# Second attention: another order of the jobs in a step, turns and value products one step older

### What does this kernel compute?

```python
def _L1_xattn_ref(x, context, mask, Wq, Wkv, Wout, bout):   # 16 heads of 64, D = 128
    k, v = jnp.split(context @ Wkv, 2, axis=-1)
    q = x @ Wq
    q, k, v = (_split_heads(q), _split_heads(k), _split_heads(v))
    dots = jnp.einsum('bhnd,bhmd->bhnm', q, k) * SCALE
    dots = dots - (1.0 - mask.astype(jnp.float32))[:, None, :, None] * MASK_NEG
    attn = jax.nn.softmax(dots, axis=-1)
    out = jnp.einsum('bhnm,bhmd->bhnd', attn, v)
    ...
    return out @ Wout + bout
...
x = x + _L0_xattn_ref(_layernorm(x), ctx, ctx, mask, ...)
x = x + _L0_ffn_ref(_layernorm(x), ...)
x = x + _L1_xattn_ref(_layernorm(x), ctx, mask, ...)
x = x + _L1_ffn_ref(_layernorm(x), ...)
```

### What was edited?

The three older kinds of work keep their code; what changes is the list of jobs and the buffers it needs. In a step, pv is now that of s-3 and the turns are those of s-2, both between the two halves of scores; k, q and v come behind the second half. There is one step more. The weights have six slots (three units) for four, the keys' and queries' rings go from four to three, the three last early value projections stand in steps 1 and 2 (before: 2, 4 and 6), and q is made one step later.

```diff
-K_RING = 4
+K_RING = 3
...
-    SLOTS, BANKS, QPAIRS = 4, 4, 4
+    SLOTS, BANKS, QPAIRS = 6, 4, 3
...
-    STEPS = UNITS + 2
+    STEPS = UNITS + 3
     extra = {s: [] for s in range(STEPS)}
     v_left = [("v", 0, 1, t) for t in range(V_EARLY + 3, NT)]
     for n, j in enumerate(v_left):
-        extra[2 + 2 * n].append(j)
+        extra[1 + n // 2].append(j)
     PER = U // 2
     for n, (b, half) in enumerate(((1, 0), (1, 1)), 1):
         for t in range(NT):
             extra[2 + PER * n + PER * t // NT].append(("v", b, half, t))
     for n in range(1, PAIRS1):
         b, p = divmod(n, HP)
-        extra[max(0, QT * n - 3)].append(("q", b, p))
+        extra[max(0, QT * n - 2)].append(("q", b, p))
 
         for c in range(NC):
             extra[0 if n == 1 else QT * n - 3 + c // 2].append(("k", b, p, c))
-    extra[U + 1].append(("y", 0))
+    extra[U + 2].append(("y", 0))
 
     def step(s):
 
-        first, second = ([("t", s - 1, i, c) for c in range(NC)] if 1 <= s <= UNITS else [] for i in range(2))
-        pv = [("pv", s - 2)] if s >= 2 else []
+        turns = [("t", s - 2, i, c) for i in range(2) for c in range(NC)] if 2 <= s < UNITS + 2 else []
+        pv = [("pv", s - 3)] if s >= 3 else []
         half = [[("scores", s, k)] if s < UNITS else [] for k in range(2)]
         v, k, other = ([j for j in extra[s] if j[0] in kind] for kind in ("v", "k", "qy"))
-        if s == UNITS + 1:
+        if s == UNITS + 2:
             return pv + [("project", HP - 1, HP)]
-        most = [("project", 0, HP - 1)] if s == UNITS else []
-        return [*half[0], *most, *pv, *v, *k, *other, *half[1], *first, *second]
+        most = [("project", 0, HP - 1)] if s == UNITS + 1 else []
+        return [*half[0], *most, *pv, *turns, *half[1], *k, *other, *v]
...
-                if half == 0 and d >= 2:
-
-                    dve.wait_ge(s_filled, jobs.filled(("t", d - 2, i, NC - 1)))
+                if half == 0 and d >= 3:
+
+                    dve.wait_ge(s_filled, jobs.filled(("t", d - 3, i, NC - 1)))
...
-                    if j == todo[0] and 1 <= s <= UNITS:
+                    if 1 <= s <= UNITS and j == (todo[0] if s > 2 else ("scores", s, 1)):
                         reciprocal(2 * s - 2)
                         reciprocal(2 * s - 1)
```

More of the change, by code:

```diff
@@ L1426, in cross_attention_1 @@
     PAIRS1 = B * HP
-    SLOTS, BANKS, QPAIRS = 4, 4, 4
+    SLOTS, BANKS, QPAIRS = 6, 4, 3
     TB = BANK // P
-    assert 2 * DH == P and B == 2 and QT == 2 and INNER == 2 * BANK and NC == 4 and HP == 8 and K_RING == 4
-    STEPS = UNITS + 2
+    assert 2 * DH == P and B == 2 and QT == 2 and INNER == 2 * BANK and NC == 4 and HP == 8 and K_RING == 3
+    STEPS = UNITS + 3
     extra = {s: [] for s in range(STEPS)}
```

### What does the profiler show before the change?

How to read it: one execution, slowest core, us unless ns; L and a number is a source line. 1 busy time by engine, 2 the same in 40 slices (tenths; PEclk the granted TensorE clock), 3 DMA queues, 4 the chain that set the end, 5 groups by cost and what they waited for, 6 DMA issues and landing times. The chain is left out here.

```text
span 642.0 us, 15514 instructions; the slowest of 8 cores (638.1 to 642.0 us)
## 1 busy us (share of the span) xinstructions
PE 600.2 (93%) x5608; PEld 363.5 (57%) x5608; DVE 448.2 (70%) x1083; ACT 459.0 (71%) x1309; POOL 298.7 (47%) x445
## 2 busy tenths in 40 slices
PE   7879999999999978699999999999999999999877
PEld 6433322452333345257777777778777777768635
DVE  4769999788888664566676676766776766665356
ACT  4769999889999954367677675755666667767434
POOL 2331224155345500356657656467585768643114
PEclk9999999999999999989999999999999999999979
DMA  7038621100000000100000001000000000000000
GB/s 184 19 87 199 166 53 26 28 2 2 1 2 2 2 2 1 37 2 2 2 2 2 1 3 34 3 1 2 2 2 6 17 23 2 1 3 2 2 0 17
DMA packets 19571, 15.08 MB, mean 23 GB/s; under 512 B 8052, under 2 KB 17015, under 8 KB 19368
## 3 DMA queue, kind: packets, MB, share of 16 engines
q1 hardware_dynamic: 19496, 14.09, 8.9%
HBM read 10.67 MB, written 0.26 MB: 17 GB/s over the span
## 5 line engine op out<-in xcount | busy, mean ns | idle before, releaser
L951 ACT ACTIVATE a_e<-a_score,a_neg_max 128x256 f32<-128x256 f32 (+1 forms) x416 | 189.0, 617 | 12.7 <-DVE a_neg_max L1059 12.5
L1855 DVE TENSOR_SCALAR_CACHE_REDUCE a_e<-a_score,mask_fill 128x577 f32<-128x577 f32 (+1 forms) x128 | 131.7, 1048 | 48.0 <-PE a_score L1638 48.0
L1799 POOL TENSOR_SCALAR a_e<-a_e,a_recip 128x1601 f32<-128x1601 f32 x64 | 102.0, 1604 | 118.5 <-DVE a_recip L1867 118.5
L1059 DVE TENSOR_REDUCE a_neg_max<-a_score 128x2 f32<-128x512 f32 (+1 forms) x208 | 132.3, 677 | 28.6 <-PE a_score L781 28.1
L951 ACT ACTIVATION_READ_ACCUMULATOR a_e<-a_score,a_neg_max 128x1 f32 (+1 forms) x416 | 130.8, 352 | 0.0
L1702 ACT ACTIVATE a_eT<-a_bank 128x512 f32<-128x512 f32 (+1 forms) x160 | 77.5, 533 | 44.3 <-PE a_bank L1602 44.2
L1709 ACT ACTIVATE a_e<-a_e,a_least 128x1601 f32<-128x1601 f32 x64 | 103.5, 1620 | 1.6 <-DVE a_least L1862 1.6
L1602 PE MATMUL a_bank<-ident,a_e 128*128 128x128 f32 (+1 forms) x832 | 99.3, 276 | 2.8 <-POOL a_e L1799 2.8
L1615 PE MATMUL a_bank<-a_eT,v 128*64 128x128 f32 (+1 forms) x1664 | 98.0, 274 | 0.7 <-DVE a_eT L1831 0.7
L1615 PEld LDWEIGHTS a_bank<-a_eT,v 128*64 128x64 f32 (+1 forms) x1664 | 90.2, 137 | 13.8 <-issue 12.7
L1602 PEld LDWEIGHTS a_bank<-ident,a_e 128*128 128x128 f32 (+1 forms) x832 | 89.6, 140 | 7.0 <-issue 4.1
(11 more groups left out here) (247 smaller groups left out, 691.7 us busy)
## 6 DMA issues: line engine op xcount, KB each, us to landing
a_k_op<-a_k_parts SPq DMA_DIRECT2D x28, 100.1 KB, 2.2
a_mask_i<-in_mask_BxSxS_ik SPq DMA_DIRECT2D x3, 512.0 KB, 7.6
a_mask_i<-in_mask_BxSxS_ik SPq DMA_DIRECT2D x1, 1089.0 KB, 11.0
a_ctx_rows<-in_ctx SPq DMA_DIRECT2D x2, 512.0 KB
a_wkv_in<-in_L_xattn_Wkv SPq DMA_DIRECT2D x1, 1024.0 KB
a_mask_i<-in_mask_BxSxS_ik SPq DMA_DIRECT2D x1, 577.0 KB, 10.4
a_ctx_rows<-in_ctx SPq DMA_DIRECT2D x2, 256.0 KB, 3.9
a_wq_in<-in_L_xattn_Wq SPq DMA_DIRECT2D x1, 512.0 KB
```

Source lines behind the costliest of these rows:

```text
L951: ex = nc.scalar.activation(e[n % SLOTS][0:r, i, :], score[w % SCORES][0:r, i % 2, :], ACT.Exp, bias=neg_max[n % SLOTS][0:r, i:i + 1], acc ...
L1059: nc.vector.tensor_reduce(neg_max[n % SLOTS][0:r, w % 2 * 2:w % 2 * 2 + 2], score[w % SCORES][0:r, :, :], AX.X, ALU.max, negate=True).then ...
L1799: nc.gpsimd.tensor_scalar(x, x, recip[u % SLOTS][:, 0:1], 1.0, ALU.mult, ALU.mult).then_inc(s_norm, 1)
L1855: nc.vector.tensor_scalar(e[u % SLOTS][:, w], taken(i, half), sh.mask_fill[:, b * QT + q:b * QT + q + 1], None, ALU.add, ALU.min, accum_ou ...
```

### How fast was the old version?

| what | value |
|---|---|
| median of 3 executions | 643.57 us |
| the profiled execution | 643.8 us, span of the slowest core 642.0 us |
| spans of the 8 cores | 638.1 to 642.0 us |
| granted TensorE clock, mean of a core | 0.989 to 0.997 |
| second attention's scores, first and last matmul of L1638 | 263.1 and 585.8 us |
| last projection of the second attention | 602.65 us |
| busy of 20 us from 340 us on: TensorE, VectorE, ScalarE, GpSimd | 20.00, 13.35, 14.94, 12.98 us |
| busy over the whole span: TensorE, VectorE, ScalarE, GpSimd | 93, 70, 71, 47% |
| one value projection, start to the next job's start (L1595) | 0.66 us |
| granted clock, 260 to 280 us and in every 20 us from 280 to 600 us | 0.91, then 1.00 |

### What did the forecast say?

The prediction took TensorE's work and waits to bound the kernel: 7 + 4 us of missing filling, less 1.9 us at the end and 1 us at the start, made about +8 us, likeliest 651 us, range 645 to 655.

### Did it help?

Slower: a run takes 2.2% more time than it did.

The changed kernel takes 659.27 us (median of 4 executions, 656.69 to 664.41), the kernel before beside it 644.55 us. The ratio is 1.0224 (95% interval 1.0192 to 1.0257): slower by 2.2%, though the interval leaves open whether by more than 2%. Now and then the cores of one die run at a lower granted clock: the ratios leave the executions out that were longest by it (here 664.41 us), the medians don't, and the ratio here still holds one of 661.78 us with two cores at 0.973 to 0.976, without which the changed kernel's 656.69 and 656.76 us lie 1.9% above the kernel before.

A forecast was written before the change was run, and what follows sets the result against it.

The forecast's parts named there:

- What bounds the kernel: From 280 to 560 us TensorE has no idle time, so only its work or waits can move the time there.
- The missing filling: Between second and next first score half: 0.7 us missing ten times (7 us), 2.0 us in steps 29, 30 (4 us).
- The start: Start of second attention: two gaps of about 2.6 us replace one of 4.5 us and its slower clock; 1 us won.
- The clock: In each of 12 steps new gaps might lower the granted clock: 1 to 1.5 us more, some 666 us; chance 0.10.
- The end: End of second attention: older turns remove three waits of 0.62 us for GpSimd's weights, about 1.9 us won.
- The sum: Whole kernel: 7 + 4 - 1.9 - 1 = about +8 us, 1.2% slower; likeliest time 651 us.

### Why the prediction missed

**What bounds the kernel: right.** TensorE had no idle time from 280 to 560 us before, and the time moved by what TensorE waits for; other engines' load didn't change.

**The missing filling: right, term by term.** The prediction said that from the start of a second half to the next first half 2.83 us pass, that 0.7 us is missing in steps 3 to 9 and 26 to 28 and 2.0 us in steps 29 and 30, and none in 10 to 25; 11 us in all. Measured: 2.83 us, ten waits of 0.60 to 0.74 us, 2.00 and 1.91 us, none between; 10.6 us. This is the main cause of the outcome: with the turns put behind the second half in just the steps from 3 on without value projections, everything else of the change kept, the twelve waits vanish, the steps that held them take 11.4 us less, and the kernel takes 646.33 us, ratio 1.0036 to the kernel before for 1.0224.

**The start: the step that failed most.** The prediction counted two gaps of about 2.6 us in place of one of 4.5 us, and 1 us won. The gaps are 2.60 and 4.88 us. It took the takes of step 1 to follow their scores, and overlooked that VectorE comes to them only behind the low part of a query, which waits 3.76 us for ScalarE's high part, behind four copies of keys. The same chain had made the one gap of 4.54 us before: there VectorE waits 3.32 us for the high part. Before, waits at the start were 4.54, 0.41 and 0.95 us, now 7.48 us: 1.6 us more. The slower clock, which was to be won back in part, takes 1.6 us from the matmuls there in both kernels ((2.59 - 1.40) + (1.75 - 1.30) before, (1.56 - 0.84) + (2.19 - 1.30) after), and the first turns take 3.43 us for 3.02, at a granted clock of 1.00. So the start costs 2.0 us on the traced core, not -1: 3 us of the miss. Up to step 3 four of the other cores take 2.1 to 2.3 us longer than the traced one, as the clock falls behind the first gap too. With the query made ahead of the keys in step 0 alone, the long gap falls to 2.6 us and this stretch takes 24.3 to 25.4 us for 25.2 to 28.8.

**The clock: named as the way to the other side, then left out of the sum.** The prediction gave 1 to 1.5 us for each of 12 gaps, or nothing. It came behind one of the twelve on the traced core, the 2.00 us one: (1.92 - 1.40) + (4.10 - 2.99) = 1.6 us, by starts of the jobs. Waits up to 0.74 us left the granted clock at 1.00, as three waits of 0.62 us had before. With turns put behind the half in steps 29 and 30 alone these two steps took 16.5 us on every core, 5.7 us less than before that edit on the two cores that had lost their clock and 4.0 us less on the six that had kept it.

**The end: mis-sized.** The prediction won 1.9 us by the three waits for GpSimd. They went, but the 26 turns behind the last scores now take 3.84 us from start to start for 3.02, as ScalarE has both exponentials of the last unit ahead of its copies there: 1.1 us won in place of 1.9.

**The sum.** On the traced cores: 10.6 + 1.6 + 0.4 + 1.6 - 1.1 = 13.1 us of the 13.7 us measured. The other 0.6 us lie within the 0.8 us by which the twelve waits are worth more, 11.4 us, when the steps are measured from start to start. The forecast of 8 us is short by 3 us at the start, 1.6 us of clock and 0.8 us at the end. The profiled executions differ by 12.9 us, at 656.7 us already over the range that ended at 655.

**What the parts are worth.** With the order inside the step put back and only the age, slots and rings changed the kernel takes 648.42 us, ratio 1.0060. The kernel before with only the rings of three and the moved projections takes 643.90 us, ratio 0.9995. In the attention, mean of the eight cores, the order costs 9.7 us (353.7 for 344.0) and the age with its slots, in the old order, 3.8 us (344.0 for 340.2), although the older turns save 1.9 us of waits. With the new order kept in the first three steps and wherever value projections fill it, everything together costs only 1.4 us (341.6). The older turns had little to win: GpSimd's weights were late only at the ends.

### What carries over to other kernels?

Where one buffer is overwritten in turn, list for each reuse what TensorE does between the last write and the next, and hold it against the time of the readers, in every kind of step: this body had plenty of work, but in 12 of 32 steps not at that place. Before forecasting a ramp, follow each in-order engine's list, not the data: a take that is ready waits behind a copy that isn't. When work is moved behind an engine's long operations, count how many jobs later its bank comes round again.

### What did the runs show of the hardware?

In one execution, one wait of 2.00 us at the same point of the program was followed by a lower granted clock on two cores (0.60 over 578 to 582 us on core 2) and not on the other six, where the same twelve matmuls took 1.47 us. Counted from each core's own start, the wait ended 0.8 and 0.9 us earlier on two of the six and 1.0 to 1.8 us later on four. In the same execution a wait of 2.60 us in step 0 was followed by the lower clock on six cores (on four the next twelve score matmuls took 1.56 us for 0.84, on two the twelve key matmuls 3.6 and 3.7 us for 2.05) and not on the other two. In the kernel with the query first, the wait of 2.00 us lowered it on six cores of eight. So what a wait costs in clock differs from core to core within one execution. The Trainium skill ("TensorE: Matmul & The Clock Gate", What's actually happening) says that the gate passes either half or all of the clock's pulses, 1.2 or 2.4 GHz. The 0.60 is a mean over 4 us and agrees if most of them were at the lower level.
